# A feed-forward pipeline with the root two periods ahead: more copies of the statistics, another order on VectorE and GpSimd

## The chip, the cores and the metric

One core of one Trainium2 chip runs the whole kernel. The metric is the device time of one execution in microseconds (us), as the median of several runs. The profile is one further execution under the hardware profiler. Engines are named as in the profile: PE is TensorE, DVE is VectorE, ACT is ScalarE, POOL is GpSimd, SP is SyncE, which here issues the DMAs.

## The reference

The kernel is one layer of a vision transformer on 128 images of 3 x 224 x 224 in float32. What matters here is its last part. Shapes: 196 tokens of 128 features for each image.

```python
h = _L0_tok_ref(x, w, b, 16)                                   # patches, (128, 196, 128)
h = h + _L0_attn_ref(_layernorm(h), ...)                       # batch-normed, relu
h = h + _L0_ffn_ref(_layernorm(h), fc1_w, fc1_b, fc2_w, fc2_b)

def _L0_ffn_ref(x, fc1_w, fc1_b, fc2_w, fc2_b):
    ll, lh, hl, hh = _haar_dwt2(x)                             # pairs of tokens, pairs of features
    ll_up = _interp_linear_last(ll, c)                         # 64 -> 128
    h = gelu(einsum('bfc,hc->bfh', ll_up, fc1_w) + fc1_b)      # 128 -> 512
    ll_new = einsum('bfh,oh->bfo', h, fc2_w) + fc2_b           # 512 -> 64
    return _haar_idwt2(ll_new, lh, hl, hh)
```

The Haar transform mixes two neighbouring tokens with two neighbouring features. Only its mean part, ll, goes through the two matrices, so the kernel adds to the normalised tokens ln the difference between new and old ll, spread over 2 x 2 values. The interpolation is folded into the first matrix, the old ll into the product with the constant `pairsum`.

## The kernel before, in words

The program has two blocks. The first embeds the patches, runs the attention of all images, keeps the projected attention output in SBUF (`oT`) and the embedded tokens h in DRAM (`h_spill`), and gathers the statistics of the batch norm. The change leaves it alone.

The second block, from line 893, is the feed-forward stage. It works on pairs of images, 64 in all (`NP`). Each engine has a function `period(t)`, called for t from -7 to 64, in which the engine does one step for each of several pairs at once: what stands behind `a = t.plus(3)` is done for pair t+3. `pair_range` (line 880) writes out the first periods, runs a hardware loop of four periods a turn in the middle, and writes out the last nine. Engines have their own queues and meet only by semaphores. So the order in `period` is the order of work on an engine, written by hand, and a wait stops all that is behind it on the same engine. `a.total(per, c)` is the count that a semaphore has once pair a has been served, `a.odd` the buffer of two, `a.place` the buffer of four.

The steps of one pair, with the lines that the profile names and the period in which they are done (before the change):

- SP, t+7: `hin`, the pair's h, comes from DRAM (L902). SP, t-1: `fin` goes out (L907).
- ACT, t+6: batch norm and relu of `oT` into `yrel` (L1028). POOL, t+6: x2 = yrel + hin (L990), 128 features x 392 tokens.
- PE, t+4: four transposes turn x2 into tokens, 98 partitions x 4 tiles x 128 features, in a PSUM bank of `Q_T` (L1076). There are two banks, by `a.odd`. They are read until `res` is done.
- DVE, t+4: `bn_stats` of the four tiles (L944), then `bn_aggr` into mean and variance, `mv2` (L951). POOL, t+4: variance + eps, `ve2` (L999), and its power -0.5, `rs2` (L1001). These are the statistics and the root of the layer norm. Each of mv2, ve2 and rs2 exists once.
- DVE, t+3: `off2` = -mean x root for two of the four tiles (L935), a `scalar_tensor_tensor` on 2 numbers per partition with both inputs in SBUF; then the normalised tokens `ln` of tiles 0 and 1 (L938). ACT, t+3: `ln` of tiles 2 and 3 with off2 as its bias (L1039).
- POOL, t+3: `chan`, the sum of neighbouring features (L1009), and `z`, the sum of neighbouring tokens (L1014). DVE, t+3: `res` = tokens + ln (L970).
- PE, t+2: z is turned into `Q_Z` (L1115); ACT, t+2: `zT` (L1060).
- PE, t+1: the first matrix, 16 matmuls into two banks (L1098); ACT, t+1: gelu into `hid`, four activations (L1046).
- PE, t: `pairsum` (L1089) and the second matrix, 16 matmuls (L1106), into `Q_D`; ACT, t: `dT` with its bias (L1053).
- PE, t-1: dT is turned back into `Q_F` (L1084); DVE, t-1: `fin` = res + Q_F, two additions (L959).

The order within a period is, on DVE: off2 and ln (t+3), statistics and aggregation (t+4), fin (t-1), res (t+3). On POOL: x2 (t+6), ve2 and rs2 (t+4), chan and z (t+3). On ACT: relu (t+6), ln (t+3), gelu (t+1), dT (t), zT (t+2). On PE: token transposes (t+4), dT transpose (t-1), pairsum (t), first matrix (t+1), second matrix (t), z transpose (t+2).

Two guards keep the single copies whole: the aggregation of pair t+4 waits until both ln of pair t+3 are done, on DVE and on ACT, as these read mv2 and rs2, and ve2 and rs2 on POOL wait for the same. `settle` is an increment of a semaphore that nobody waits for; it carries waits.

## Time and profile before

| | |
|---|---|
| median of 3 runs | 1588.08 us (1585.17 to 1588.3) |
| the profiled execution | 1586.55 us |
| its span, first to last instruction | 1584.8 us |
| PE, DVE, ACT, POOL busy in the span | 92%, 74%, 74%, 63% |
| the feed-forward stage | from 1284 us of the span to its end, some 300 us |

The span counts from the first to the last instruction on the core; the execution's own time is a little longer. A row of the list in order of time gives start and duration in us, then engine, line, operation, the tile written and the tiles read, and in brackets how long the engine had been idle and on whom it waited. Busy shares of POOL and PE are rough.

### The profile page before, as it was taken

The numbers are of one execution on the slowest core, as the hardware profiler recorded it, in microseconds if no ns is written. First come the engines' busy times: TensorE is split into PE (matmuls) and PEld (weight loads), VectorE is DVE, ScalarE is ACT, GpSimd is POOL, SyncE is SP. The second block draws the span as 40 slices with busy tenths as digits, with TensorE's granted clock in tenths as the row PEclk, the third lists the DMA queues.
The fourth block names the chain that finished last, engine by engine and source line by source line (L and its number), as shares of the span: only waits on it lengthen the run. The fifth ranks groups of instructions, "written<-read, shape, count | busy, mean of one in ns | idle before, by whom it ended". The sixth has DMA issues, their size and how long they took to land. (4 is left out here: it accounts for less than half of the span.)

```text
span 1584.8 us, 55697 instructions
## 1 busy us (share of the span) xinstructions
PE 1452.9 (92%) x16430; PEld 1158.7 (73%) x16430; DVE 1169.8 (74%) x3477; ACT 1173.7 (74%) x2882; POOL 999.1 (63%) x1619
## 2 busy tenths in 40 slices
PE   4799999999999999999999999999999847777777
PEld 3677777777777777777777777777777626566665
DVE  1477777777777777777777777777777748888886
ACT  0477888877888878888878888877888737776775
POOL 4666666666666666666666666666666237777774
PEclk7899999999999999999999999999999968999998
DMA  7766666666666666666666666667665013333332
GB/s 160 146 129 144 135 135 139 138 138 141 135 136 139 139 139 140 136 135 139 138 140 141 135 135 139 138 139 141 135 136 108 15 36 83 91 93 95 96 91 68
DMA packets 257687, 195.53 MB, mean 123 GB/s; under 512 B 25520, under 2 KB 257328, under 8 KB 257648
## 3 DMA queue, kind: packets, MB, share of 16 engines
q1 hardware_dynamic: 257648, 195.05, 58.7%
q8 instruction: 20, 0.33, 0.1%
q14 instruction: 19, 0.16, 0.0%
HBM read 91.39 MB, written 25.69 MB: 74 GB/s over the span
## 5 line engine op out<-in xcount | busy, mean ns | idle before, releaser
L501 DVE TENSOR_REDUCE rmax<-bank 98x2 f32<-98x392 f32 x1024 | 529.9, 559 | 157.4 <-PE bank L643 149.2
L394 ACT ACTIVATE probs<-two_banks 98x392 f32<-98x392 f32 x1024 | 478.8, 494 | 93.3 <-PE two_banks L651 93.2
L316 POOL COPY xcol<-xin 96x392 f32<-96x392 f32 x512 | 426.5, 862 | 18.5 <-DMA xin<-in_x 11.3
L686 PE MATMUL bank<-xstep,w_embed 128*128 128x196 f32 x1536 | 366.9, 348 | 11.5 <-DMA xstep<-xcol 9.3
L643 PEld LDWEIGHTS bank<-kT,qT 64*98 64x98 f32 x2048 | 222.5, 160 | 128.5 <-issue 80.0
L643 PE MATMUL bank<-kT,qT 64*98 64x196 f32 x2048 | 309.1, 269 | 7.6 <-ACT probs L394 3.1
L651 PE MATMUL two_banks<-qT,kT 64*98 64x196 f32 x2048 | 302.3, 271 | 1.4 <-ACT probs L394 1.2
L686 PEld LDWEIGHTS bank<-xstep,w_embed 128*128 128x128 f32 x1536 | 250.6, 193 | 18.7 <-issue 8.7
L625 PE MATMUL bank<-probs,vpad 98*32 98x196 f32 x4096 | 223.1, 335 | 0.0
L651 PEld LDWEIGHTS two_banks<-qT,kT 64*98 64x98 f32 x2048 | 212.5, 160 | 3.9 <-ACT probs L394 2.5
L325 POOL TENSOR_TENSOR kst<-xn,kst 98x256 fp32r<-98x256 f32 x128 | 94.0, 735 | 133.1 <-ACT kst L382 133.1
L404 ACT ACTIVATE qT<-bank 128x392 fp32r<-128x392 f32 x256 | 127.4, 498 | 65.2 <-PE bank L635 65.1
L358 POOL TENSOR_SCALAR ve<-mv 98x2 f32<-98x2 f32 x128 | 24.7, 193 | 222.8 <-DVE mv L556 222.8
L549 DVE BATCH_NORM_STATS2 st<-bank 98x6 f32<-98x128 f32 x256 | 63.5, 291 | 132.3 <-PE bank L746 132.3
L399 ACT ACTIVATE kT<-bank 128x392 fp32r<-128x392 f32 x256 | 127.5, 498 | 33.5 <-PE bank L635 33.4
L625 PEld LDWEIGHTS bank<-probs,vpad 98*32 98x32 f32 x4096 | 106.7, 109 | 55.2 <-issue 28.5
L635 PE MATMUL bank<-identr,kst 98*128 98x98 f32 x1024 | 135.8, 256 | 2.0 <-POOL kst L325 1.3
L635 PE MATMUL bank<-identr,qst 98*128 98x98 f32 x1024 | 130.3, 251 | 1.7 <-ACT kT L399 1.0
L1076 PE MATMUL bank<-ident,x 128*98 128x128 f32 x256 | 45.6, 304 | 84.8 <-DVE res L970 76.5
L635 PEld LDWEIGHTS bank<-identr,kst 98*128 98x128 f32 x1024 | 102.9, 141 | 24.5 <-POOL kst L325 2.2
L1039 ACT ACTIVATE ln<-bank,off,rs 98x128 f32<-98x128 f32 x128 | 51.7, 453 | 82.3 <-DVE ln L938 72.0
L635 PEld LDWEIGHTS bank<-identr,qst 98*128 98x128 f32 x1024 | 104.5, 141 | 2.4 <-issue 1.1
(102 smaller groups left out, 2693.9 us busy)
## 6 DMA issues: line engine op xcount, KB each, us to landing
xin<-in_x SPq DMA_DIRECT2D x384, 196.0 KB, 3.4
xstep<-xcol SPq DMA_DIRECT2D x768, 98.0 KB, 2.8
h_spill<-hT SPq DMA_DIRECT2D x128, 98.0 KB, 1.8
hin<-h_spill SPq DMA_DIRECT2D x64, 196.0 KB, 2.7
out<-fin SPq DMA_DIRECT2D x64, 196.0 KB
qT<-mT SPq DMA_DIRECT2D x128, 6.1 KB
oT<-in_L_tok_w SPq DMA_DIRECT2D x1, 384.0 KB, 3.2
oT<-in_L_attn_wo SPq DMA_DIRECT2D x1, 256.0 KB, 3.0
```

Source lines behind the costliest of these rows:

```text
L316: pool.tensor_copy(xcol[a.place % 2][:, per * j:per * j + per, :], columns[:, per * j:per * j + per, :]).then_inc(gathered, 1)
L325: pool.tensor_tensor(kst[:, :, :, 3 * C:4 * C].bitcast(F32R), xn[s][:, :, :].rearrange("p t (h c) -> p t h c", c=C), kst[:, :, :, 0:C], AL ...
L394: nc.scalar.activation(probs[u // 2][:, e::2, :], P_SC[e][0:HALF, 0:2 * TOK], ACT.Exp)\
L399: nc.scalar.activation(kT[a.place][:, 2 * w:2 * w + 2, :], P_MIX[:, 0:2 * TOK], ACT.Copy)\
L404: nc.scalar.activation(qT[a.place][:, 2 * w:2 * w + 2, :], P_MIX[:, 0:2 * TOK], ACT.Copy)\
L501: nc.vector.reduce_max(rmax[a.place % 2][:, it, first:first + 2], P_MAX[u % 2][0:HALF, 0:2 * TOK].rearrange("p (q j) -> p q j", q=2), AX.X)\
L549: nc.vector.bn_stats(st1[:, it, :], P_TOK[0:HALF, E * it:E * it + E])\
L625: i = nc.tensor.matmul(P_Y[32 * hh:32 * hh + 32, TOK * grp:TOK * grp + TOK], vpad[a.place][:, jt, 4 * grp + hh, :], probs[g][:, hh, :], st ...
L635: i = nc.tensor.transpose(P_MIX[:, TOK * q + HALF * it:TOK * q + HALF * it + HALF].bitcast(F32R), stack[:, it, h:h + 2, :].rearrange("p h ...
L643: i = nc.tensor.matmul(P_MAX[e][0:HALF, TOK * q:TOK * q + TOK], qT[a.place][64 * e:64 * e + 64, pr, HALF * it:HALF * it + HALF], kT[a.plac ...
L651: i = nc.tensor.matmul(P_SC[e][0:HALF, TOK * q:TOK * q + TOK], kT[a.place][64 * e:64 * e + 64, pr, HALF * jt:HALF * jt + HALF], qT[a.place ...
L686: i = nc.tensor.matmul(P_EMB[:, 0:TOK].rearrange("p (f i) -> p f i", f=SPLIT), w_embed[:, step, :], xstep[a.place % 2][:, c, :, col:col + ...
```

## The change

- `mv2` and `rs2` exist four times, `off2` and `z` twice; `Q_T` has four banks instead of two. `Q_Z` and `Q_F` share one bank, in different columns.
- Token transposes, statistics, aggregation and root are done for pair t+5 instead of t+4; relu and x2 for t+7 instead of t+6; the load of hin for t+8 instead of t+7. off2, ln, chan, z, res and all that follows keep their periods. There is one more period in all, as the lead is 8.
- DVE's aggregation moves from ahead of fin to behind fin. POOL's ve2 and rs2 move from ahead of chan and z to behind them, to the end of the period.
- The guards of the single copies go; guards that look two or four pairs back take their place. As Q_Z and Q_F lie in one bank, the dT transpose now waits for zT of pair t+1 and the z transpose for fin of pair t-1, which is done in the same period.

```diff
@@ -814,19 +814,20 @@
...
         st2 = sb("st2", [HALF, 4, 6])
-        mv2 = sb("mv2", [HALF, 4, 2])
+        mv2 = [sb(f"mv2{k}", [HALF, 4, 2]) for k in range(UN)]
         ve2 = sb("ve2", [HALF, 4])
-        rs2 = sb("rs2", [HALF, 4])
-        off2 = sb("off2", [HALF, 2])
+        rs2 = [sb(f"rs2{k}", [HALF, 4]) for k in range(UN)]
+        off2 = [sb(f"off2{k}", [HALF, 2]) for k in range(2)]
         ln = [sb(f"ln{k}", [HALF, 4, E]) for k in range(2)]
...
         chan = sb("chan", [HALF, 4, FEAT])
-        z = sb("z", [HALF, 2, FEAT])
+        z = [sb(f"z{k}", [HALF, 2, FEAT]) for k in range(2)]
         zT = [sb(f"zT{k}", [2 * FEAT, HALF]) for k in range(UN)]
...
         fin = [sb(f"fin{k}", [HALF, 4, E]) for k in range(2)]
-        Q_T, Q_Z, Q_D, Q_F, Q_H = bank[0:2], bank[2], bank[3], bank[4], two_banks
+        Q_T, Q_D, Q_H = bank[0:4], bank[4], two_banks
+        Q_Z, Q_F = bank[5][:, 0:HALF], bank[5][:, 128:128 + 2 * FEAT]
 
...
@@ -894,7 +895,7 @@
...
                 def period(t):
-                    a = t.plus(7)
+                    a = t.plus(8)
                     if a.exists():
...
@@ -908,7 +909,7 @@
...
 
-                pair_range(sp, period, 7)
+                pair_range(sp, period, 8)
                 for k in range(2):
...
@@ -924,7 +925,7 @@
...
                 def tiles(a):
-                    return Q_T[a.odd][0:HALF, :].rearrange("p (n e) -> p n e", n=4)
+                    return Q_T[a.place][0:HALF, :].rearrange("p (n e) -> p n e", n=4)
 
...
@@ -932,23 +933,20 @@
...
                             dve.wait_ge(z_ready, a.plus(-2).total(1, 1))
-                        nc.vector.scalar_tensor_tensor(off2[:, :], mv2[:, 2:4, 0], -1.0, rs2[:, 2:4], ALU.mult,
-                                                       ALU.mult).then_inc(off2_ready, 1)
+                            dve.wait_ge(ln_act_ready, a.plus(-2).total(2, 2))
+                        nc.vector.scalar_tensor_tensor(off2[a.odd][:, :], mv2[a.place][:, 2:4, 0], -1.0,
+                                                       rs2[a.place][:, 2:4], ALU.mult, ALU.mult)\
+                            .then_inc(off2_ready, 1)
                         for n in range(2):
-                            nc.vector.tensor_scalar(ln[a.odd][:, n, :], tiles(a)[:, n, :], mv2[:, n, 0:1],
-                                                    rs2[:, n:n + 1], ALU.subtract, ALU.mult).then_inc(ln_ready, 1)
-                    a = t.plus(4)
+                            nc.vector.tensor_scalar(ln[a.odd][:, n, :], tiles(a)[:, n, :], mv2[a.place][:, n, 0:1],
+                                                    rs2[a.place][:, n:n + 1], ALU.subtract, ALU.mult).then_inc(ln_ready, 1)
+                    a = t.plus(5)
                     if a.exists():
                         dve.wait_ge(x2_turned, a.total(1, 1))
+                        if a.after(1):
+                            dve.wait_ge(mv2_ready, a.total(4, 0))
                         for n in range(4):
                             nc.vector.bn_stats(st2[:, n, :], tiles(a)[:, n, :]).then_inc(st2_in, 1)
-                        dve.wait_ge(st2_in, a.total(4, 4))
-                        if a.after(1):
-                            dve.wait_ge(ln_ready, a.total(2, 0))
-                            dve.wait_ge(ln_act_ready, a.total(2, 0))
-                        settle(dve)
-                        for n in range(4):
-                            nc.vector.bn_aggr(mv2[:, n, :], st2[:, n, :]).then_inc(mv2_ready, 1)
                     a = t.plus(-1)
...
@@ -961,6 +959,14 @@
...
                                 .to_broadcast([HALF, 2, FEAT, 2]), ALU.add).then_inc(fin_ready, 1)
+                    a = t.plus(5)
+                    if a.exists():
+                        dve.wait_ge(st2_in, a.total(4, 4))
+                        if a.after(4):
+                            dve.wait_ge(ln_act_ready, a.plus(-4).total(2, 2))
+                        settle(dve)
+                        for n in range(4):
+                            nc.vector.bn_aggr(mv2[a.place][:, n, :], st2[:, n, :]).then_inc(mv2_ready, 1)
                     a = t.plus(3)
...
@@ -970,7 +976,7 @@
...
 
-                pair_range(dve, period, 7)
+                pair_range(dve, period, 8)
 
...
@@ -981,7 +987,7 @@
...
                 def period(t):
-                    a = t.plus(6)
+                    a = t.plus(7)
                     if a.exists():
...
@@ -989,17 +995,6 @@
...
                                            ALU.add).then_inc(x2_ready, 1)
-                    a = t.plus(4)
-                    if a.exists():
-                        pool.wait_ge(mv2_ready, a.total(4, 4))
-                        if a.after(1):
-                            pool.wait_ge(ln_ready, a.total(2, 0))
-                            pool.wait_ge(ln_act_ready, a.total(2, 0))
-                        settle(pool)
-                        pool.tensor_scalar(ve2[:, :], mv2[:, :, 1], EPS, 1.0, ALU.add, ALU.mult).then_inc(ve2_ready, 1)
-                        pool.wait_ge(ve2_ready, a.total(1, 1))
-                        pool.tensor_tensor(rs2[:, :], ve2[:, :], minus_half[0:HALF, :], ALU.pow)\
-                            .then_inc(rs2_ready, 1)
                     a = t.plus(3)
...
@@ -1009,19 +1004,32 @@
...
                         pool.wait_ge(chan_ready, a.total(1, 1))
+                        if a.after(2):
+                            pool.wait_ge(z_turned, a.plus(-2).total(1, 1))
+                        pool.tensor_tensor(z[a.odd][:, :, :], chan[:, 0::2, :], chan[:, 1::2, :],
+                                           ALU.add).then_inc(z_ready, 1)
+                    a = t.plus(5)
+                    if a.exists():
+                        pool.wait_ge(mv2_ready, a.total(4, 4))
                         if a.after(1):
-                            pool.wait_ge(z_turned, a.total(1, 0))
-                        pool.tensor_tensor(z[:, :, :], chan[:, 0::2, :], chan[:, 1::2, :],
-                                           ALU.add).then_inc(z_ready, 1)
-
-                pair_range(pool, period, 7)
+                            pool.wait_ge(rs2_ready, a.total(1, 0))
+                        settle(pool)
+                        pool.tensor_scalar(ve2[:, :], mv2[a.place][:, :, 1], EPS, 1.0, ALU.add, ALU.mult)\
+                            .then_inc(ve2_ready, 1)
+                        pool.wait_ge(ve2_ready, a.total(1, 1))
+                        if a.after(4):
+                            pool.wait_ge(ln_act_ready, a.plus(-4).total(2, 2))
+                        pool.tensor_tensor(rs2[a.place][:, :], ve2[:, :], minus_half[0:HALF, :], ALU.pow)\
+                            .then_inc(rs2_ready, 1)
+
+                pair_range(pool, period, 8)
 
...
                 def period(t):
-                    a = t.plus(6)
+                    a = t.plus(7)
                     if a.exists():
...
@@ -1036,8 +1044,9 @@
...
                         for n in range(2, 4):
-                            nc.scalar.activation(ln[a.odd][:, n, :], Q_T[a.odd][0:HALF, E * n:E * n + E],
-                                                 ACT.Identity, bias=off2[:, n - 2:n - 1], scale=rs2[:, n:n + 1])\
+                            nc.scalar.activation(ln[a.odd][:, n, :], Q_T[a.place][0:HALF, E * n:E * n + E],
+                                                 ACT.Identity, bias=off2[a.odd][:, n - 2:n - 1],
+                                                 scale=rs2[a.place][:, n:n + 1])\
                                 .then_inc(ln_act_ready, 1)
...
@@ -1057,31 +1066,33 @@
...
                             act.wait_ge(ffn_out, a.plus(-4).total(1, 1))
-                        nc.scalar.activation(zT[a.place][:, :], Q_Z[:, 0:HALF], ACT.Copy).then_inc(zT_ready, 1)
-
-                pair_range(act, period, 7)
+                        nc.scalar.activation(zT[a.place][:, :], Q_Z, ACT.Copy).then_inc(zT_ready, 1)
+
+                pair_range(act, period, 8)
 
...
                 def period(t):
-                    a = t.plus(4)
+                    a = t.plus(5)
                     if a.exists():
...
                         pe.wait_ge(x2_ready, a.total(1, 1))
-                        if a.after(2):
-                            pe.wait_ge(res_ready, a.plus(-2).total(1, 1))
+                        if a.after(4):
+                            pe.wait_ge(res_ready, a.plus(-4).total(1, 1))
                         for r in range(2):
...
                                 n = 2 * r + d
-                                i = nc.tensor.transpose(Q_T[a.odd][0:HALF, E * n:E * n + E],
+                                i = nc.tensor.transpose(Q_T[a.place][0:HALF, E * n:E * n + E],
                                                         x2[a.odd][:, r, d::2], ident[:, :])
...
                         pe.wait_ge(dT_ready, a.total(1, 1))
-                        if a.after(1):
+                        if a.plus(2).exists():
+                            pe.wait_ge(zT_ready, a.plus(2).total(1, 1))
+                        elif a.after(1):
                             pe.wait_ge(fin_ready, a.total(2, 0))
-                        nc.tensor.transpose(Q_F[0:HALF, 0:2 * FEAT], dT[:, :], ident[:, :]).then_inc(d_turned, 1)
+                        nc.tensor.transpose(Q_F[0:HALF, :], dT[:, :], ident[:, :]).then_inc(d_turned, 1)
                     if t.exists():
...
@@ -1110,12 +1121,14 @@
...
                         pe.wait_ge(z_ready, a.total(1, 1))
-                        if a.after(1):
+                        if a.plus(-3).exists():
+                            pe.wait_ge(fin_ready, a.plus(-3).total(2, 2))
+                        elif a.after(1):
                             pe.wait_ge(zT_ready, a.total(1, 0))
-                        nc.tensor.transpose(Q_Z[:, 0:HALF], z[:, :, :].rearrange("p r f -> p (r f)"),
+                        nc.tensor.transpose(Q_Z, z[a.odd][:, :, :].rearrange("p r f -> p (r f)"),
                                             ident[0:HALF, 0:HALF]).then_inc(z_turned, 1)
 
-                pair_range(pe, period, 7)
+                pair_range(pe, period, 8)
 
```

## Rows read from the trace of the kernel before

**Rows 1.** The page: span, busy time of each engine, and one kind of DMA issue.

```profile
span 1584.8 us, 55697 instructions
...
PE 1452.9 (92%) x16430; PEld 1158.7 (73%) x16430; DVE 1169.8 (74%) x3477; ACT 1173.7 (74%) x2882; POOL 999.1 (63%) x1619
...
hin<-h_spill SPq DMA_DIRECT2D x64, 196.0 KB, 2.7
```

**Rows 2.** Busy time by stretch: us, five engines (instructions), granted clock, DMA share, GB/s.

```profile
1290.00:1310.00 20.00, 8.14 (x40) 6.00 (x40) 10.89 (x45) 8.55 (x18) 13.24 (x19) 0.50 0.24 61
1375.00:1440.00 65.00, 47.10 (x610) 40.03 (x608) 55.83 (x213) 45.81 (x135) 49.15 (x77) 1.00 0.35 94
```

**Rows 3.** Instructions in order of time, filling: start, duration, engine, line, tiles [idle before].

```profile
1293.97 1.01 POOL L990 TENSOR_TENSOR x<-yrel,hin 128x392 f32<-128x392 f32 x1 [1.63 <-DMA hin<-h_spill]
1295.07 0.20 POOL L999 TENSOR_SCALAR ve<-mv 98x4 f32<-98x4 f32 x1
...
1296.34 1.01 POOL L990 TENSOR_TENSOR x<-yrel,hin 128x392 f32<-128x392 f32 x1
1296.41 0.96 DVE L935 SCALAR_TENSOR_TENSOR off<-mv,rs 98x2 f32<-98x2 f32 x1 [2.44 <-POOL rs L1001]
```

**Rows 4.** The same, end of the stage: last off2 and last fin.

```profile
1567.91 0.57 DVE L935 SCALAR_TENSOR_TENSOR off<-mv,rs 98x2 f32<-98x2 f32 x1
...
1581.20 0.75 DVE L959 TENSOR_TENSOR fin<-res,bank 98x256 f32<-98x256 f32 x2 [1.03 <-PE bank L1084]
```

**Rows 5.** Waits, 1310 to 1560 us: who for whom, us in total, times, longest.

```profile
POOL ve L999 <- DVE mv L951: 51.3, 58, 1.3
...
DVE off L935 <- POOL rs L1001: 17.7, 55, 1.3
DVE mv L951 <- ACT ln L1039: 16.9, 58, 0.7
```

**Rows 6.** DVE in order of time, one period in the middle of the stage.

```profile
1430.25 0.48 DVE L935 SCALAR_TENSOR_TENSOR off<-mv,rs 98x2 f32<-98x2 f32 x1 [0.35 <-POOL rs L1001]
1430.65 0.72 DVE L938 TENSOR_SCALAR ln<-bank,mv,rs 98x128 f32<-98x128 f32 x2
1431.29 0.88 DVE L944 BATCH_NORM_STATS2 st<-bank 98x6 f32<-98x128 f32 x4
1432.48 0.38 DVE L951 BATCH_NORM_AGGREGATE mv<-st 98x2 f32<-98x6 f32 x4 [0.32 <-ACT ln L1039]
1432.80 0.75 DVE L959 TENSOR_TENSOR fin<-res,bank 98x256 f32<-98x256 f32 x2
1433.59 0.69 DVE L970 TENSOR_TENSOR res<-bank,ln 98x512 f32<-98x512 f32 x1
1434.59 0.48 DVE L935 SCALAR_TENSOR_TENSOR off<-mv,rs 98x2 f32<-98x2 f32 x1 [0.31 <-POOL rs L1001]
```

**Rows 7.** The other engines in the same period.

```profile
1429.11 1.02 POOL L1001 TENSOR_TENSOR rs<-ve,minus_half 98x4 f32<-98x4 f32 x1
...
1429.95 0.69 PE L1076 MATMUL bank<-ident,x 128*98 128x128 f32 x4 [1.11 <-DVE res L970]
1430.10 0.61 POOL L1009 TENSOR_TENSOR chan<-ln 98x256 f32<-98x256 f32 x1
...
1430.79 0.46 POOL L1014 TENSOR_TENSOR z<-chan 98x128 f32<-98x128 f32 x1
...
1431.29 1.01 POOL L990 TENSOR_TENSOR x<-yrel,hin 128x392 f32<-128x392 f32 x1
1431.54 0.81 ACT L1039 ACTIVATE ln<-bank,off,rs 98x128 f32<-98x128 f32 x2 [1.36 <-DVE ln L938]
...
1432.77 0.30 PE L1115 MATMUL bank<-ident,z 98*128 98x98 f32 x1
...
1433.16 0.19 POOL L999 TENSOR_SCALAR ve<-mv 98x4 f32<-98x4 f32 x1 [0.85 <-DVE mv L951]
1433.44 1.02 POOL L1001 TENSOR_TENSOR rs<-ve,minus_half 98x4 f32<-98x4 f32 x1
```

## The prediction

> **What bounds the kernel now.** The page comes first, for its span and its busy shares [rows 1]: no engine is full over the whole span, so the stages have to be read apart. The change touches only the feed-forward stage, so the table by stretches comes next [rows 2]. In a stretch of 65 us in its middle DVE is busy for 55.83 us (86%), POOL 49.15, PE 47.10, ACT 45.81, the DMA engines 0.35. Here too every engine has room, DVE least. One pair of images takes 4.31 us: the first off2 starts at 1296.41, the last at 1567.91, 63 pairs later [rows 3, 4]; 271.5 / 63 = 4.31. With DVE busy for 3.7 us of that, something makes DVE wait.
>
> The waits name it [rows 5]: POOL's ve2 waits for DVE's mv2 (51.3 us in 58 times), DVE's off2 for POOL's rs2 (17.7), DVE's mv2 for ACT's ln (16.9). One period in order of time closes the ring [rows 6, 7]. DVE aggregates at 1432.48; POOL starts ve2 at 1433.16 and rs2 at 1433.44; rs2 ends at 1434.46, DVE starts off2 at 1434.59, then its two ln, the four statistics, a wait for ACT's ln, and the next aggregation. Since mv2 and rs2 exist once, one pair's root has to be done before the next pair's can begin: the period is a latency, not a load.
>
> One duration is odd: off2 computes 2 numbers per partition and takes 0.48 us. It starts at 1430.25 and ends at 1430.73, while POOL's chan ends at 1430.71 [rows 6, 7]. In the filling of the pipeline it takes 0.96, from 1296.41 to 1297.37, where POOL's x2 runs from 1296.34 to 1297.35 [rows 3]. So off2 does not get through while POOL runs; it finishes 0.02 us behind POOL's instruction. The ln and statistics of DVE run beside POOL's z and x2 at their usual length.
>
> **The change, part by part.** (1) mv2 and rs2 get four copies, the turned tokens four banks, and DVE's statistics and POOL's root belong to pair t+5, while off2 and ln stay at t+3. The root is then two periods old when it is used, and off2 no longer waits for a root just made. This removes the ring. mv2's wait for ACT's ln (0.32 us of idle time) [rows 6] goes too: it now looks four pairs back.
>
> (2) DVE's order becomes off2, ln, statistics, fin, aggregation, res. Start to start [rows 6]: ln 0.64; statistics 0.88 less the 0.08 by which an instruction starts before its forerunner ends (off2 ends 1430.73, ln starts 1430.65) = 0.80; fin 0.75 - 0.08 = 0.67; aggregation 0.32; res 0.69 - 0.08 = 0.61. Sum 3.04. off2 by itself no row shows: between 0.08 and the 0.48 it takes now. I take 0.1, as its work is tiny. DVE's own period: 3.15, between 3.1 and 3.5. Fin ahead of the aggregation also covers the statistics' own completion.
>
> (3) POOL's order becomes x2, chan, z, ve2, rs2. Start to start [rows 3, 7]: rs2 0.99 (1429.11 to 1430.10); x2 1.01 less the 0.03 by which chan overlaps rs2 = 0.98; chan 0.69; z 0.46 plus the gap ahead of ve2 with nothing to wait for, 0.09 (x2 ends 1294.98, ve2 starts 1295.07) = 0.55; ve2 0.28. Sum 3.49. To it come one more wait ahead of rs2 and off2 slipping between two POOL instructions: between -0.12 (the gaps hidden) and +0.3; I take 0.06. POOL's own period: **3.55**, between 3.37 and 3.8.
>
> (4) PE: from the first x2 turn at 1429.95 to the end of the z turn at 1433.07 is 3.12 [rows 7], dense. Q_Z and Q_F move into one bank, and two waits come in. The dT turn waits for the last zT: behind it on PE are the pairsum and hidden matmuls, and DVE's fin waits for it. The z turn waits for this period's fin: behind it stand ACT's zT, ACT's next relu and PE's next turns. Fin to z turn to zT to dT turn to fin is 0.75 + 0.30 + 0.3 + 0.3 with some 0.1 at each handover, 2.1 us in a period of 3.5. I cost these waits at nothing; cover 1.4 us.
>
> (5) ACT's work, 45.81 us in 65 / 4.31 = 15.1 pairs, is 3.0 a pair; it now waits for ln at 1431.54 [rows 7] and keeps slack. The loads go one pair further ahead and their issue stays behind a store on SP: a landing takes 2.7 us [rows 1] and has over one period. The DMA share goes from 0.35 to about 0.42. Both at nothing.
>
> (6) Fill and drain: the lead grows from 7 to 8 periods. The first off2 hangs, as now, on the first root, not on the lead. But where the stage begins, with PE busy for 8.14 of 20 us, the granted clock is 0.50, TensorE's lower level (1.2 of 2.4 GHz) [rows 2]; there its period is twice 3.12 = 6.2 us; two periods at that pace lose 2 us more than now against the shorter one. The drain, 14.0 us from the last off2 to the end of the last fin (1581.95) [rows 4], has the same steps; a lead of DVE is worth nothing there. 4 us in all, between 0 and 8.
>
> **The sum.** POOL sets the period: 3.55 above DVE's 3.15, PE's 3.12 and ACT's 3.0. DVE, ahead of it, waits only where off2 meets POOL. 63 x (4.31 - 3.55) = 47.9 us gone, 4 back: -43.9. The profiled execution took 1586.55 us, 1.75 over its span, and its sum gives 1542.7; the median of the three runs, 1588.08, is 1.5 above it, inside their scatter. I say 1543. With 3.37 and no loss it would be 1527, with 3.8 and 4 lost 1558; the low end needs every gap hidden at once, so 1531 is taken (3.37 with 4 lost).
>
> **The rivals.** They hang on which of two instructions comes first. Counted from the start of an aggregation, rs2 starts 0.96 later (1432.48 to 1433.44), some hundredths more for its added wait. off2 of the next pair comes at 0.32 + 0.61 = 0.93, plus up to 0.1 for res's waits. They come within 0.1 us of each other.
>
> A: **rs2 first and off2 held behind it.** off2 then ends with rs2, at 0.96 + 1.02 + 0.02 = 2.00; ln starts at 1.92, and 0.64 + 0.80 + 0.67 later the next aggregation, at 4.03, some 4.05 with its waits. The ring is closed again, through POOL's hold on off2 and not through a semaphore. 63 x 0.26 = 16.4, 4 back: 1574. For it: [rows 3] show off2 held by whatever POOL runs, and x2 had a start of 0.07 us there. Against it: off2 seems a little earlier; once it gets through before rs2, DVE runs ahead by 0.4 us a period and meets z or x2 instead, which costs only slack. Also the pipeline fills with DVE ahead, as fin is not there yet. No row has off2 beside rs2.
> The Trainium skill, page SBUF — State Buffer, section Who interferes with whom, says a DVE instruction with two SBUF inputs contends with a GpSimd instruction that reads SBUF, and that the one issued first has the shared ports for its whole length. off2 and rs2 both are such; by that rule A holds wherever rs2 starts first. The trace agrees for chan and x2 (off2 ends 0.02 us behind each) and shows nothing for rs2.
>
> B: **A mix**, off2 behind rs2 in some periods, or POOL's gaps wider than taken: a period of 3.8 to 4.0, so 1558 to 1571.
>
> C: **Slower.** What waits for nothing follows rs2 without a gap (it ends at 1430.13, chan starts at 1430.10, [rows 7]), and x2 would. If POOL, with x2 queued, keeps its turn, off2 is held through both: it ends at 0.96 + 1.02 - 0.03 + 1.01 + 0.02 = 2.98, ln starts at 2.90, the next aggregation comes at 5.01. 63 x 0.70 = 44 us lost and 4 more: 1635. It decides from the point at which off2 comes later than rs2 every time and a waiting DVE instruction is passed over. Against it: that needs x2's inputs ready each time, and a DVE that slips is met by another gap, that between chan and z (1430.71 to 1430.79). Few rows bear on it.
>
> D: **No change**: another ring of about 4.3 us, through fin, the z turn, zT and the dT turn. The rows give that ring 2.1 us, so it would need a wait that I have not seen.
>
> **How the numbers follow.** Forecast (POOL's period, 3.37 to 3.8) 0.68; B 0.12; A 0.12; C 0.04; D 0.03; below 1531 0.01. The forecast and B together hold 0.80: the range is 1531 to 1571. Faster by over 0.2% (3 us, about what a measurement of this kernel can tell from no change) is the forecast, B, A and the remainder below: 0.93. Within 0.2% is D, 0.03; slower is C, 0.04.
>
> **What would show it.** Right: off2 starts about 3.55 us apart; POOL has hardly any idle time ahead of ve2, its busy share in the stage goes from 76% to some 92%; off2's wait for rs2 and mv2's for ACT's ln are gone from the list of waits; off2 is still longer than 0.2 us and ends with a POOL instruction. A: off2 about 1 us long, ending with rs2, and POOL idle ahead of ve2. C: off2 of over 1.5 us, ending with x2. D: idle time of DVE ahead of fin, or of PE ahead of the dT or z turn. The forecast is wrong if the period is over 3.8, or if an engine other than POOL has no idle time in it.

## The result, and the profile after

The changed kernel takes 1538.02 us (median of 4 runs, 1536.9 to 1538.82) against 1587.71 (4 runs): ratio 0.9689, 95% interval 0.9673 to 0.9706. The profiled execution took 1538.22 us, so 48.3 less than that of before.

The page of the changed kernel (span; busy time):

```profile
span 1536.4 us, 55835 instructions
...
PE 1452.3 (95%) x16430; PEld 1155.4 (75%) x16430; DVE 1155.3 (75%) x3477; ACT 1174.3 (76%) x2882; POOL 996.9 (65%) x1619
```

The table by stretches of its feed-forward stage, with the columns of [rows 2]:

```profile
1375.00:1440.00 65.00, 57.03 (x744) 47.60 (x740) 65.00 (x257) 57.49 (x169) 59.60 (x92) 1.00 0.42 114
```

POOL is busy for 59.60 us of 65, 92%, as foretold. DVE's 65.00 was not: it has no idle time at all in the record. Off2 explains it, as the list in order of time shows, here with the batch norm's aggregation that opens the stage, the first off2, one period of DVE and then the same period of POOL, and the last off2:

```profile
1285.19 3.62 DVE L919 BATCH_NORM_AGGREGATE bn<-ostats 128x2 f32<-128x768 f32 x1 [0.32 <-PEq L228]
...
1297.34 0.96 DVE L937 SCALAR_TENSOR_TENSOR off<-mv,rs 98x2 f32<-98x2 f32 x1 [0.87 <-POOL rs L1022]
...
1403.47 0.68 DVE L937 SCALAR_TENSOR_TENSOR off<-mv,rs 98x2 f32<-98x2 f32 x1
1404.07 0.72 DVE L941 TENSOR_SCALAR ln<-bank,mv,rs 98x128 f32<-98x128 f32 x2
1404.71 0.87 DVE L949 BATCH_NORM_STATS2 st<-bank 98x6 f32<-98x128 f32 x4
1405.51 0.73 DVE L957 TENSOR_TENSOR fin<-res,bank 98x256 f32<-98x256 f32 x2
1406.16 0.37 DVE L969 BATCH_NORM_AGGREGATE mv<-st 98x2 f32<-98x6 f32 x4
1406.45 0.65 DVE L976 TENSOR_TENSOR res<-bank,ln 98x512 f32<-98x512 f32 x1
1407.06 0.58 DVE L937 SCALAR_TENSOR_TENSOR off<-mv,rs 98x2 f32<-98x2 f32 x1
...
1403.11 1.02 POOL L996 TENSOR_TENSOR x<-yrel,hin 128x392 f32<-128x392 f32 x1
1404.09 0.61 POOL L1004 TENSOR_TENSOR chan<-ln 98x256 f32<-98x256 f32 x1
1404.78 0.46 POOL L1009 TENSOR_TENSOR z<-chan 98x128 f32<-98x128 f32 x1
1405.33 0.19 POOL L1017 TENSOR_SCALAR ve<-mv 98x4 f32<-98x4 f32 x1
1405.60 1.02 POOL L1022 TENSOR_TENSOR rs<-ve,minus_half 98x4 f32<-98x4 f32 x1
1406.59 1.02 POOL L996 TENSOR_TENSOR x<-yrel,hin 128x392 f32<-128x392 f32 x1
...
1518.81 0.30 DVE L937 SCALAR_TENSOR_TENSOR off<-mv,rs 98x2 f32<-98x2 f32 x1
```

Off2 starts at 1403.47 and ends at 1404.15, x2 ends at 1404.13: it is held, 0.68 us long, and the time counts as busy. It ends with x2 although chan has begun at 1404.09. From the first off2 to the last are 221.5 us for 63 pairs, 3.515 each, where [rows 3, 4] gave 4.31. The waits between 1310 and 1515 us have lost off2's for rs2 and ve2's for mv2 [rows 5]; instead of them the first places of the list (who for whom, us in total, times, longest) are now

```profile
PEld bank L1095 <- ACT dT L1062: 30.8, 53, 0.6
PE bank L1095 <- ACT zT L1069: 20.9, 51, 0.4
ACT hid L1055 <- PE two_banks L1109: 16.9, 37, 1.4
ACT ln L1047 <- DVE ln L941: 8.0, 19, 0.6
```

L1095 is the dT turn. PE waits there 51 times for zT, and ACT's gelu (L1055) waits for the first matrix. The prediction names the first of these waits and costs it at nothing; the second it does not name.

The first block, which the change leaves alone, varies by more than 10 us between profiled executions: the aggregation that opens the stage starts between 1281.9 and 1294.6 us in those below. So the runs are compared by the length of the stage, from that row to the end of the span: 300.6 us before (1584.8 - 1284.23), 251.2 after (1536.4 - 1285.19). "Period" is the mean distance of off2 over 40 pairs in the middle, 16 to 56, worked out from the starts. Each ratio is to the kernel before as it ran in the same round, 1587.1 to 1588.5 us.

| kernel | median us | ratio to before (95%) | stage us | period us |
|---|---|---|---|---|
| before | 1587.7 | 1 | 300.6 | 4.30 |
| changed | 1538.0 | 0.967 to 0.971 | 251.2 | 3.53 |
| pool_more | 1551.5 | 0.971 to 0.982 | 263.3 | 3.75 |
| z_on_pe | 1538.6 | 0.963 to 0.974 | 253.2 | 3.50 |
| d_turn_late | 1541.7 | 0.964 to 0.976 | 250.1 | 3.53 |
| both_moves | 1543.4 | 0.967 to 0.981 | 254.0 | 3.58 |
| x2_half | 1538.8 | 0.966 to 0.975 | 250.2 | 3.49 |
| x2_half_d_late | 1529.8 | 0.960 to 0.965 | 245.7 | 3.41 |
| ve2_on_dve | 1530.8 | 0.961 to 0.971 | 244.8 | 3.42 |
| ve2_on_dve_d_middle | 1547.8 | 0.967 to 0.978 | 259.9 | 3.66 |
| aggregation_first | 1538.3 | 0.962 to 0.976 | 252.9 | 3.54 |
| root_one_period_ahead | 1644.9 | 1.027 to 1.039 | 359.7 | 5.29 |
| off2_one_input_before | 1575.1 | 0.989 to 0.993 | 287.5 | 4.12 |
| probe_beside_rs2 | 1592.4 (one run) | | 302.9 | 4.30 |

### The profile page after: what moved, and what is told of

Its sections match the earlier page's. It is cut to its first block and busy times, and to the rows that moved or that the text cites. A ratio compares the mean times of both kernels' runs of the same rounds, so it can differ in the third digit from the quotient of the medians.

```text
span 1536.4 us, 55835 instructions
## 1 busy us (share of the span) xinstructions
PE 1452.3 (95%) x16430; PEld 1155.4 (75%) x16430; DVE 1155.3 (75%) x3477; ACT 1174.3 (76%) x2882; POOL 996.9 (65%) x1619
## 5 line engine op out<-in xcount | busy, mean ns | idle before, releaser
L686 PEld LDWEIGHTS bank<-xstep,w_embed 128*128 128x128 f32 x1536 | 250.1, 192 | 19.1 <-issue 8.3
L1055 ACT ACTIVATE hid<-two_banks,b_ffn 128x196 f32<-128x196 f32 x256 | 87.7, 427 | 22.8 <-PE two_banks L1109 22.5
L360 POOL TENSOR_TENSOR rs<-ve,minus_half 98x2 f32<-98x2 f32 x128 | 91.0, 711 | 10.7
```

The lines of the kernel that those rows point to most:

```text
L686: i = nc.tensor.matmul(P_EMB[:, 0:TOK].rearrange("p (f i) -> p f i", f=SPLIT), w_embed[:, step, :], xstep[a.place % 2][:, c, :, col:col + ...
L1055: nc.scalar.activation(hid[a.odd][:, k, :].rearrange("p (r i) -> p r i", r=2), Q_H[:, :, HALF * k:HALF * k + HALF], ACT.Gelu, bias=b_ffn1[ ...
```

## The experiments

Two theories stood against each other. P: POOL's own work sets the period. R: a ring through PE and ACT does, that is, a chain of waits that ends where it began. Its new edge is PE's new wait for zT ahead of the dT turn; behind that turn stand pairsum and the first matrix, on which ACT's gelu, dT and the next zT wait. The chain that ended last (start, us, engine and line) goes round it in the early part of the stage:

```profile
1331.29 0.29 PE bank L1095
1331.58 0.20 PE bank L1100 x2
1331.77 1.09 PE two_banks L1109 x16
...
1332.89 0.03 ACT hid L1055
...
1333.21 0.52 ACT hid L1055 x2
...
1333.82 0.17 ACT hid L1055
...
1334.13 0.05 ACT dT L1062
...
1334.36 0.29 ACT zT L1069
...
1334.78 0.29 PE bank L1095
```

From one dT turn to the next (1331.29 to 1334.78) it is 3.49 us; the pieces between are handovers. That is as near to POOL's period as can be. The trace shows both paces. From pair 13 on, counted from 0, POOL's x2 come every 3.54 us on average. PE is behind: from the end of x2 to its turn pass 4.6 us for pair 6, and up to pair 39 PE turns a pair every 3.49 us and catches up. From pair 44 on it is mostly 2.4 us behind and keeps POOL's 3.54. So R is the pace at which PE works off what it lags behind, and POOL's is the one it ends at. Whether POOL's pace is that of its own work, the experiments tell.

### POOL's own work

pool_more:

```diff
+                        pool.tensor_scalar(idle[:, :], minus_half[0:HALF, :], EPS, 1.0, ALU.add, ALU.mult)
                         pool.wait_ge(ve2_ready, a.total(1, 1))
```

> The changed kernel with one more small instruction on POOL in each period, a copy of ve2 into a tile that nobody reads (ve2 takes 0.19 us, 0.28 start to start). Theory P, POOL's own work sets the period of 3.54 us: 64 x 0.2 to 0.28 = 13 to 18 us longer, 1551 to 1556. Rival R, the ring from the dT turn over the first matrix, gelu, dT and zT back to the dT turn (3.49 us) sets it: POOL has room, no more than 3 us longer.

The median grew by 13.4 us, the stage by 12.1, the period by 0.22. The added instruction takes 0.26 us from start to start. Ahead of rs2 the changed kernel has a gap of 0.16 us instead of 0.08 in two of four periods; behind the added instruction this is gone, 0.04 us a period on average. POOL's own sum so grows by 0.22, and the period by the same: P holds, POOL's time is paid in full.

### Lighter on POOL, one way and another

z_on_pe:

```diff
-                        pool.tensor_tensor(z[a.odd][:, :, :], chan[:, 0::2, :], chan[:, 1::2, :],
-                                           ALU.add).then_inc(z_ready, 1)
...
+                        for d in range(2):
+                            i = nc.tensor.matmul(Q_Z, chan[a.odd][:, d, :, :].rearrange("p r f -> p (r f)"),
+                                                 ident[0:HALF, 0:HALF], start=(d == 0), stop=(d == 1),
+                                                 skip_group_check=True)
```

> The changed kernel with the second addition of the Haar sum taken from POOL: PE turns the two halves of chan and adds them up in PSUM (one more matmul, 0.11 us start to start). The output is the same up to rounding. POOL's own period falls from 3.54 to about 3.0. Theory P with nothing else near: the period falls to DVE's 3.15 or so, 22 us less, about 1516. P with R as the next ring: it stops at 3.49, 3 us less, 1535. R alone: no change.

No gain: the period is 3.50, and the stage, which loses 3 us outside its 40 middle pairs, is 2.0 us longer. PE in order of time in this run (start, duration), then ACT's zT and the weight load of the dT turn:

```profile
1403.07 1.14 PE L1104 MATMUL two_banks<-zT,w_ffn 64*128 64x98 f32 x16
...
1404.96 0.69 PE L1124 MATMUL bank<-ident,chan 98*128 98x98 f32 x4
1405.48 0.60 PE L1080 MATMUL bank<-ident,x 128*98 128x128 f32 x4
1406.14 0.29 PE L1090 MATMUL bank<-ident,dT 128*98 128x128 f32 x1
...
1406.56 0.35 PE L1104 MATMUL two_banks<-zT,w_ffn 64*128 64x98 f32 x2
...
1405.72 0.28 ACT L1064 ACTIVATE zT<-bank 128x98 f32<-128x98 f32 x1
...
1406.11 0.12 PEld L1090 LDWEIGHTS bank<-ident,dT 128*98 128x98 f32 x1 [0.24 <-ACT dT L1057]
```

The two matmuls of z (L1124) are four instructions in the record, 0.52 us from the first to the token turn behind them and 0.62 in the chain that ended last; the single turn of z in the changed kernel takes 0.14 from start to start (1399.94 to 1400.08). So PE has little room left, and the expectation had priced a matmul at a transpose's length. But PE is not full. It stands idle for 0.06 us ahead of the dT turn (1406.08 to 1406.14), which starts 0.14 us behind the end of zT (1406.00), as in the changed kernel. The token turns ahead of it take 0.66 us from start to start, where they mostly take 0.44 in both_moves with no wait behind them. With 0.44, PE's own steps add up to 0.52 + 0.44 + 0.12 + 0.29 + 1.07 + 0.82 = 3.26. The ring from one dT turn to the next is 3.49 (1402.65 to 1406.14). So this run stops at R, as "P with R as the next ring" said of the period; the 3 us of time did not come.

d_turn_late and both_moves. The four lines of the dT turn go from ahead of pairsum to behind the first matrix:

```diff
-                        nc.tensor.transpose(Q_F[0:HALF, :], dT[:, :], ident[:, :]).then_inc(d_turned, 1)
...
                         i.then_inc(hid_out, 1)
+                    a = t.plus(-1)
+                    if a.exists():
+                        pe.wait_ge(dT_ready, a.total(1, 1))
...
+                        nc.tensor.transpose(Q_F[0:HALF, :], dT[:, :], ident[:, :]).then_inc(d_turned, 1)
```

> The changed kernel with PE's dT turn moved from ahead of pairsum and the first matrix to behind them, so that the first matrix no longer stands behind the wait for zT of this turn. That opens ring R. Theory P: no change, within 2 us, as POOL's 3.54 stays. R: the period falls to 3.2 or less in POOL's absence, 10 us or more.

> z on PE and the dT turn behind the first matrix together. If POOL (3.54) and ring R (3.49) are two bounds one behind the other, only this run gets past both: the period falls to what DVE and PE need, 3.15 to 3.3, so 1538 - 64 x (3.52 - 3.22) = 1519, between 1513 and 1526. If one of them is no bound, this run equals the better of the two runs alone.

With the late turn alone the period stays at 3.53 and the stage is 1.1 us shorter, as P says; its median is 3.7 higher with a first block that was 8 us longer in the profiled execution. With both it is 3.58: PE's own steps are 3.38 with the two matmuls of z (0.52) and a late dT turn that takes 0.24 where it took 0.12, and on top the z matmuls wait 0.19 for DVE's fin, which the late turn delays. The expectation of both_moves failed because it priced the second matmul at 0.11 us and left out the wait for fin.

A cleaner test takes work from POOL and gives none to PE. x2_half, and the same with the late turn, x2_half_d_late:

```diff
-                        pool.tensor_tensor(x2[a.odd][:, :, :], yrel[a.odd][:, :, :], hin[a.odd][:, :, :],
-                                           ALU.add).then_inc(x2_ready, 1)
+                        pool.tensor_tensor(x2[a.odd][:, :, 0:HALF], yrel[a.odd][:, :, 0:HALF],
+                                           hin[a.odd][:, :, 0:HALF], ALU.add).then_inc(x2_ready, 1)
```

> The changed kernel, but POOL adds up only the first 98 of the 196 columns of x2 of each image; the others are set to 0.5 once, so the sum is left out for half of the tokens. PE's work stays as it is, other than with z on PE, where fp32 matmuls took 0.62 us for 0.12. POOL's own period falls by some 0.5, to 3.03. P with R (3.49) as the next bound: the period falls by 0.05, 3 us in all. P without R: it falls to 3.2, 20 us in all. POOL no bound: no change.

> The same half sum, and PE's dT turn behind the first matrix. If R is what holds the run with the half sum alone, this one falls to DVE's and PE's own 3.15 to 3.25, 15 to 20 us below it. If R is no ring, both runs agree within 2 us.

x2_half: POOL's x2 takes 0.60 us for 1.02, 0.4 us less in a period and not 0.5, and the period stops at 3.49; the stage is 1.0 us shorter. Its first waits (1330 to 1505 us) are those of R, one for nearly every pair. The changed kernel has them too; what is new is that POOL now waits, as the last line shows:

```profile
PEld bank L1100 <- ACT dT L1065: 30.4, 50, 0.6
ACT hid L1058 <- PE two_banks L1114: 22.4, 50, 0.5
PE bank L1100 <- ACT zT L1072: 21.5, 50, 0.4
...
POOL x L999 <- ACT yrel L1039: 9.1, 25, 0.4
```

With the dT turn moved R's waits are gone, the period is 3.41 and the stage 4.5 us shorter. So R exists, and lies 0.04 us below POOL. The fall ended at 3.41 and not at 3.2, and a third bound shows. Its waits:

```profile
PEld bank L1133 <- DVE fin L958: 14.4, 51, 0.3
DVE fin L958 <- PE bank L1117: 11.8, 38, 0.5
...
PEld bank L1090 <- issue: 5.2, 13, 0.4
```

L1133 is the z turn: it waits for fin, which waits for the dT turn. The move that opens R puts fin's 0.9 us between the dT turn and the z turn of the same period, and PE's chain grows to 3.25 to 3.33 us. That holds for three of four periods. The fourth takes 3.75, once for each turn of the hardware loop: ahead of the token turns (L1090, the last line of the waits) PE stands idle, and the profile shows nothing that it waits for. This adds 0.11 us to the mean; what it is, no run here shows. The half of this expectation with the size failed.

### A version that computes everything

ve2_on_dve moves ve2 to DVE, behind res, with the dT turn late:

```diff
+                        dve.wait_ge(mv2_ready, a.total(4, 4))
+                        if a.after(2):
+                            dve.wait_ge(rs2_ready, a.plus(-2).total(1, 1))
+                        nc.vector.tensor_scalar(ve2[a.odd][:, :], mv2[a.place][:, :, 1], EPS, 1.0, ALU.add, ALU.mult)\
+                            .then_inc(ve2_ready, 1)
...
-                        pool.tensor_scalar(ve2[:, :], mv2[a.place][:, :, 1], EPS, 1.0, ALU.add, ALU.mult)\
-                            .then_inc(ve2_ready, 1)
```

> The changed kernel with ve2 moved from POOL to the end of DVE's period and the dT turn behind the first matrix; it computes everything. POOL's period falls from 3.54 to 3.23, DVE's rises from 3.15 to about 3.25, PE's stays 3.12. P and R together: a period of about 3.3, 14 us below the changed kernel. If something else holds 3.5: no change.

1530.8 us, a stage of 244.8 us: 6.4 shorter than the changed kernel's, where 14 were expected. PE's periods are those of x2_half_d_late, 3.30 to 3.33 in three of four and 3.75 in the fourth. It is the fastest kernel here that computes everything. The intervals of the two ratios overlap, so the gain rests on the stage in one profiled execution each and on the medians. ve2_on_dve_d_middle puts the dT turn between the two halves of the first matrix:

```diff
-                        for k in range(HT):
+                        for k in range(2):
...
+                        nc.tensor.transpose(Q_F[0:HALF, :], dT[:, :], ident[:, :]).then_inc(d_turned, 1)
...
+                        for k in range(2, HT):
```

> ve2 on DVE, and the dT turn in the middle of the first matrix instead of behind it: PE's dense chain is 3.12, and behind the late dT turn it grew by the wait for fin to 3.4. In the middle the turn still has 0.5 us more for zT than in the changed kernel, and fin gets it 0.5 us sooner than when late. Theory: a period of 3.3, 8 us less than with the late turn, about 1523. Rival: DVE or ACT hold 3.4 by themselves: no change to 1530.

It went the other way, to a period of 3.66. Its first waits are ACT's gelu for the second half of the matrix (29.3 us in 48 times) and fin for the dT turn (20.0). Both theories of the expectation failed. I have not settled which ring it is: the chain that ended last goes through pairsum, the dT turn, fin, aggregation, rs2, x2, chan, z and back to dT, through all four engines.

### The distance and the order

root_one_period_ahead:

```diff
-                    a = t.plus(5)
+                    a = t.plus(4)
                     if a.exists():
                         pool.wait_ge(mv2_ready, a.total(4, 4))
```

and so on all engines.

> The changed kernel with statistics and root one period ahead instead of two (t+4; relu and x2 t+6, the load t+7, lead 7); four copies, four banks and both new orders stay. rs2 then ends a period and off2 is the first to need it in the next. Theory: the ring closes again, and it is longer than before: from an aggregation 2.0 us to the end of rs2, off2 is held through the x2 that starts at once (1.0), then ln, statistics and fin, 2.1: a period of 5.0, 64 x 1.48 = 95 us more than the changed kernel, about 1633. Rival: the copies and the order do the work, the distance is worth one period of filling: within 5 us of 1538.

5.29 us a period, 107 us more than the changed kernel. Its list in order of time, DVE from one aggregation to the next ln and then POOL in the same stretch:

```profile
1423.49 0.37 DVE L969 BATCH_NORM_AGGREGATE mv<-st 98x2 f32<-98x6 f32 x4
...
1425.73 0.97 DVE L937 SCALAR_TENSOR_TENSOR off<-mv,rs 98x2 f32<-98x2 f32 x1 [1.31 <-POOL rs L1022]
1426.63 0.72 DVE L941 TENSOR_SCALAR ln<-bank,mv,rs 98x128 f32<-98x128 f32 x2
...
1424.33 0.19 POOL L1017 TENSOR_SCALAR ve<-mv 98x4 f32<-98x4 f32 x1
1424.68 1.02 POOL L1022 TENSOR_TENSOR rs<-ve,minus_half 98x4 f32<-98x4 f32 x1 [0.16 <-POOL ve L1017]
1425.67 1.01 POOL L996 TENSOR_TENSOR x<-yrel,hin 128x392 f32<-128x392 f32 x1
```

Off2 waits for rs2 (1.31 us idle), comes 0.06 us behind the start of x2, and is held 0.97 us. Of the 0.29 us that the foretold 5.0 lacks, 0.16 are that ve2 starts 0.84 us after the aggregation here and not 0.68, as chan and z stand before it, and 0.08 are the wider gap ahead of rs2. Copies and both orders with one period of distance are a loss of some 57 us against the kernel before, so with these orders the gain needs the second period. The distance with the old orders was not run.

aggregation_first:

```diff
                             nc.vector.bn_stats(st2[:, n, :], tiles(a)[:, n, :]).then_inc(st2_in, 1)
+                        dve.wait_ge(st2_in, a.total(4, 4))
...
+                        for n in range(4):
+                            nc.vector.bn_aggr(mv2[a.place][:, n, :], st2[:, n, :]).then_inc(mv2_ready, 1)
```

> The changed kernel with DVE's aggregation back ahead of fin. DVE then waits for the end of its own statistics, 0.1 to 0.3 us a period, and has 0.4 us to spare, as off2 is held by POOL anyway. Theory P: within 3 us of the changed kernel, off2 is held that much less. Rival: DVE is the bound (its busy share is 100%, with what it is held counted): 64 x 0.1 to 0.3 = 6 to 19 us longer.

1538.3 us, the stage 1.7 longer. DVE now stands idle for 0.18 us ahead of the aggregation. The view puts this down to ACT's ln, but that wait looks four pairs back, so it is the one for its own statistics. Off2 lasts 0.15 to 0.22 us in place of 0.6, and DVE is busy for 60.05 of 65 us: it had the time to spare, although its busy share read 100%. The order of the additions is worth nothing measurable.

### What holds off2

off2_one_input_before, on the kernel before:

```diff
-                        nc.vector.scalar_tensor_tensor(off2[:, :], mv2[:, 2:4, 0], -1.0, rs2[:, 2:4], ALU.mult,
-                                                       ALU.mult).then_inc(off2_ready, 1)
+                        for n in range(2):
+                            nc.vector.tensor_scalar(off2[:, n:n + 1], mv2[:, 2 + n, 0:1], -1.0,
+                                                    rs2[:, 2 + n:3 + n], ALU.mult, ALU.mult).then_inc(off2_ready, 1)
```

> The kernel before, with off2 computed by two tensor_scalar instructions of one number each, which have one tensor input and take the root as a scalar operand, in place of one instruction with two tensor inputs in SBUF. Theory L, off2 was held behind POOL's chan because of its second SBUF input: it takes 0.2 us for 0.57, its ring of 4.31 loses 0.35 to 0.4 a period, 22 to 25 us, about 1563. Rival: off2 takes long by itself or waits for POOL in any form: no change, or longer by one instruction.

The list in order of time, POOL's chan and DVE:

```profile
1442.30 0.61 POOL L1010 TENSOR_TENSOR chan<-ln 98x256 f32<-98x256 f32 x1
...
1442.36 0.33 DVE L936 TENSOR_SCALAR off<-mv,rs 98x1 f32<-98x1 f32 x2 [0.25 <-POOL rs L1002]
1442.61 0.72 DVE L939 TENSOR_SCALAR ln<-bank,mv,rs 98x128 f32<-98x128 f32 x2
```

Both instructions run beside chan and are done at 1442.69, 0.22 us ahead of its end. Off2 is no longer held, so L stands, and the ring of the kernel before had this hold in it. The gain is 0.17 us a period and 12.9 us in the median, half of what was foretold: two instructions cost 0.25 start to start where the held one cost 0.40 to 0.49. My 0.57 was its duration, not the time it takes from the next.

probe_beside_rs2, for rival A:

```diff
+                        nc.vector.scalar_tensor_tensor(probe[:, :], minus_half[0:HALF, 0:2], -1.0,
+                                                       ident[0:HALF, 0:2], ALU.mult, ALU.mult).then_inc(probed, 1)
                         dve.wait_ge(ln_ready, a.total(2, 2))
```

> The kernel before with one more DVE instruction of off2's kind (two SBUF inputs, 2 numbers, constants only) between fin and res, where POOL's rs2 is running. If rs2 holds such an instruction as chan and x2 do, it lasts 0.8 to 1.0 us and ends 0.02 us behind rs2, and the period of 4.31 grows by about 0.4. If rs2 does not, it lasts 0.15 us, as off2 alone did, and the period grows by no more than 0.1.

The list in order of time, POOL's ve2 and rs2 and then the probe on DVE:

```profile
1402.78 0.19 POOL L1005 TENSOR_SCALAR ve<-mv 98x4 f32<-98x4 f32 x1 [0.86 <-DVE mv L953]
1403.06 1.02 POOL L1007 TENSOR_TENSOR rs<-ve,minus_half 98x4 f32<-98x4 f32 x1
...
1403.09 0.18 DVE L970 SCALAR_TENSOR_TENSOR probe<-minus_half,ident 98x2 f32<-98x2 f32 x1
```

All 64 probes in the view of their line (duration in ns, shortest, median and longest):

```profile
L970 DVE SCALAR_TENSOR_TENSOR probe<-minus_half,ident x64: 127/155/185, 1303.0 to 1573.5; 98x2 f32<-98x2 f32 x64
```

59 of the 64 probes run beside a root. 39 of them start up to 0.03 us ahead of it and so do not test it; 20 start 0.025 to 0.055 us behind rs2 and last 0.15 to 0.19 us, with rs2 running for another 0.8. The longest of all 64 is 185 ns. rs2 does not hold such an instruction through its 1.02 us, as x2 does (0.97 above); at most for its first hundredths, since the probes that start 0.025 behind it last 0.18 and those 0.05 behind it 0.155, so that all 20 end 0.21 behind its start.

## Why the prediction was right or wrong

The time, 1538 for 1543, and the sign were right; not every step was.

**The old ring, and its going: right.** 4.31 became 3.515, and the waits of [rows 5] vanished. root_one_period_ahead closes it again.

**(3) POOL's own period of 3.55: right.** The rows above give 0.98, 0.69, 0.55, 0.27 and 0.99 = 3.48, where 3.49 was summed. So long are two of the four periods of the hardware loop; the others are 3.56 and 3.65, by gaps of 0.16 us for 0.08 ahead of rs2 in both and ahead of z in one, which makes 3.54 on average. The 0.06 that was taken on top has the right size, but not by its reason: the added wait and off2 stand in all four periods, the wider gaps do not, and what makes them is not shown. pool_more shows that POOL's work binds.

**(2) DVE's 3.15 beneath it: right.** From ln at 1404.07 to the next off2 at 1407.06 are 2.99, where 3.04 was summed; off2 alone takes 0.15 in its shortest cases, 0.1 was taken. That off2 would be held and end with a POOL instruction: right. DVE's busy share of 100% is the mark of it. By its own last sign, an engine other than POOL without idle time, the forecast would have been wrong. The sign was badly chosen, as it counts the time in which off2 is held: in aggregation_first DVE has 5 us of idle time in 65 at the same period.

**(4) The two waits on PE "at nothing; cover 1.4 us": wrong.** I followed the edges of fin, z turn, zT and dT turn, and left out what stands behind the dT turn on PE and behind that on ACT: pairsum, the first matrix, gelu and dT. With them the ring is 3.49, the cover 0.04 us, and x2_half and z_on_pe both stop there. It cost almost nothing only because POOL's period lay just above it, which was luck.

**(6) Fill and drain, 4 us: too much.** From the opening aggregation to the first off2 12.1 us, before 12.2; from the last off2 to the end of the span 17.6, before 16.9. Together 0.7. The working names only the slow clock, with 2 us (by its figures 2 x (4.31 - 3.55) = 1.5), so half of the 4 or more has no term. The longer lead costs nothing, as the first off2 hangs on the first root; the slow clock cost one period of 5.15 us (PE is busy for all of 1310 to 1313 us at a granted clock of 0.50), and the others of the filling, 2.9 to 3.9, gave that back. The sum: 63 x (4.31 - 3.515) = 50.1 less 0.7 is 49.4, the stage's own difference; the first block was 1.0 longer.

**Rival A: its mechanism falls.** In the changed kernel no off2 starts while rs2 runs. DVE is ahead of POOL, as the prediction held possible, and in pairs 16 to 59 off2 starts 0.27 us or more behind the start of x2. So only the probe tests A: rs2 does not hold such an instruction. The Trainium skill, page SBUF — State Buffer, section Who interferes with whom, says that a GpSimd instruction reading SBUF and a DVE instruction with two SBUF inputs exclude each other for the whole instruction. x2 and chan do so here, the power of rs2 with both inputs in SBUF does not (0.18 us beside 1.02). By the page A would have been 1574 wherever rs2 came first. **Rival C:** its held instruction is real, its passing over is not: in the changed kernel 51 of the 64 off2 end 0.014 to 0.021 us behind x2, and in 50 of them chan has already begun. A waiting instruction gets through at the border of two. root_one_period_ahead came near C's 1635 by another path, the shorter distance.

## What to carry to other kernels

A pipeline distance only pays if it exceeds the latency of the ring with every hold in it: against the kernel before, one period with the new orders lost 57 us here, and two gained 50. When two tiles come to share a PSUM bank, follow the new wait through everything queued behind it on its engine and on the engine that feeds on that, not only along the data. Before moving work off a bounding engine, price it on the other one from a row of the same form; and read an engine's full busy share together with the durations, since an instruction that is held counts as busy. Where an engine looks full, look for the small gap ahead of the instruction that waits: in z_on_pe 0.06 us were all that PE's idle time showed of the ring.

## What the runs showed of the hardware

A DVE instruction with two SBUF inputs and 2 numbers takes 0.15 us alone and up to 0.97 beside a POOL addition, with which it ends; POOL's power of 98 x 4 numbers, 1.02 us long, does not hold it but for its first hundredths. The same with one input and a scalar operand is not held. A waiting DVE instruction is let through between two POOL additions that follow each other without a gap. A float32 matmul of 98 columns is two instructions in the record where the turn of the same tile is one: two of them took 0.52 to 0.62 us, the turn 0.14.
